# A three-part tower on one core: expert weights split ahead into DRAM, and expert blocks of 128 tokens

**Profile.** How to read it: one execution, slowest core, us unless ns; L and a number is a source line. 1 busy time by engine, 2 the same in 40 slices (tenths; PEclk the granted TensorE clock), 3 DMA queues, 4 the chain that set the end, 5 groups by cost and what they waited for, 6 DMA issues and landing times. The chain is left out here.

```text
span 833.4 us, 20739 instructions
## 1 busy us (share of the span) xinstructions
PE 742.6 (89%) x5903; PEld 667.9 (80%) x5903; DVE 618.9 (74%) x1345; ACT 540.1 (65%) x1190; POOL 478.4 (57%) x855
## 2 busy tenths in 40 slices
PE   4999999999968999999999723999979997999796
PEld 4999999999955666777677423999879997998796
DVE  3777777777746888888888385788758875887584
ACT  4777776666643666777776321887757784877482
POOL 3455555555542555555555346567667767776663
PEclk9999999999976999999999955999989998999898
DMA  6222222222000111111111143666656575667420
GB/s 161 90 77 76 76 77 83 81 80 81 25 1 2 41 41 40 45 40 39 39 39 46 45 168 132 207 231 225 204 186 196 205 230 197 218 223 250 134 71 0
DMA packets 70639, 91.74 MB, mean 110 GB/s; under 512 B 9009, under 2 KB 61488, under 8 KB 70608
## 3 DMA queue, kind: packets, MB, share of 16 engines
q1 hardware_dynamic: 62816, 77.77, 28.6%
q0 software_dynamic: 6976, 13.30, 5.0%
q10 hardware_dynamic: 816, 0.30, 0.1%
HBM read 82.15 MB, written 14.42 MB: 116 GB/s over the span
## 5 line engine op out<-in xcount | busy, mean ns | idle before, releaser
L151 DVE TENSOR_TENSOR w_lo<-w_in,w_hi 128x512 fp32r<-128x512 f32 x138 | 118.8, 864 | 0.0
L1138 ACT ACTIVATE hidden<-wide,b_cols 128x256 f32<-128x256 f32 x184 | 77.3, 472 | 53.4 <-PE wide L157 53.4
L155 PE MATMUL bank<-w_hi,hidden_hi 128*128 128x256 f32 x368 | 108.8, 296 | 0.0
L156 PE MATMUL bank<-w_lo,hidden_hi 128*128 128x256 f32 x368 | 106.7, 290 | 0.0
L157 PE MATMUL bank<-w_hi,hidden_lo 128*128 128x256 f32 x368 | 106.7, 290 | 0.0
L155 PE MATMUL wide<-slotT_hi,w_hi 128*128 128x256 f32 x368 | 105.1, 286 | 1.4 <-DVE slotT_lo L151 1.4
L156 PE MATMUL wide<-slotT_lo,w_hi 128*128 128x256 f32 x368 | 104.7, 285 | 0.0
L157 PE MATMUL wide<-slotT_hi,w_lo 128*128 128x256 f32 x368 | 104.7, 284 | 0.0
L807 DVE TENSOR_REDUCE neg_max<-wide 128x8 f32<-128x1024 f32 x64 | 78.1, 1223 | 10.2 <-PE wide L644 10.2
L1041 POOL DMA_INDIRECT out<-finished,scatter_ids x46 | 57.2, 1243 | 49.0 <-POOL scatter_ids L1038 34.2
L1018 POOL DMA_INDIRECT normed<-normed_rows,gather_ids x46 | 61.9, 1345 | 38.2 <-POOL gather_ids L1029 38.2
(11 more groups left out here) (207 smaller groups left out, 2254.1 us busy)
## 6 DMA issues: line engine op xcount, KB each, us to landing
w_in<-in_L_ffn_W SPq DMA_DIRECT2D x46, 1024.0 KB, 5.6
xin<-in_x SPq DMA_DIRECT2D x32, 512.0 KB, 3.5
residual_rows<-row SPq DMA_DIRECT2D x32, 128.0 KB, 1.7
normed_rows<-row SPq DMA_DIRECT2D x32, 128.0 KB, 1.7
b_rows<-in_L_ffn_b SPq DMA_DIRECT2D x23, 128.0 KB
w_in<-in_L_tok_W SPq DMA_DIRECT2D x4, 256.0 KB, 4.7
qT<-max_T SPq DMA_DIRECT2D x64, 4.0 KB, 1.7
normed<-normed_rows,gather_ids POOLq DMA_INDIRECT x46, 4.4
```

The lines of the kernel that those rows point to most:

```text
L151: return nc.vector.tensor_tensor(dst, src, hi_part.bitcast(fp32), ALU.subtract)
L155: nc.tensor.matmul(acc, a_hi, b_hi, start=first, stop=False)
L156: nc.tensor.matmul(acc, a_hi, b_lo, start=False, stop=False)
L1138: last = nc.scalar.activation(hidden[:, c, :], wide[:, p, (c % 2) * SLOT_TOKENS:(c % 2 + 1) * SLOT_TOKENS], ACT.Silu, bias=b1_cols[k][:, c ...
```

**Starting point.**

| | us |
|---|---|
| three runs, median | 832.47 |
| lowest, highest | 829.52, 833.45 |
| profiled execution (span) | 833.4 |

**Computes.**

```
h = tok_mixer(x)                                   # [32, 128, 256]
h = h + attention(layernorm(h))
n = layernorm(h)                                   # normed rows
gate = softmax(n @ Wg + bg); e = argmax(gate); w = gate[e]
h = h + w * (silu(n @ W1[e] + b1[e]) @ W2[e] + b2[e])
```

**Modification.** The host hands the weights over as 64 units of 128x512. In each step of the first two parts one unit is loaded (256 KB), split into high and low part by ACT and POOL, and both parts are stored to DRAM (512 KB). The FFN loads these split weights by expert, up to three experts at a time, into a ring in SBUF, with the biases broadcast over the partitions. The token rows lie in DRAM as one row of normed and residual values, so that one gather brings both; it runs up to six blocks ahead. The 23 slots become 39 blocks of 128 tokens. In both products the tokens are now stationary and the weights move: the first is 12 matmuls of 512 columns a block instead of 48 of 256 columns a slot, the second 24 of 256 columns a block instead of 48 a slot. The hidden values come out with tokens on the partitions, so eight transposes a block are added, DVE adds the first bias, and the SiLU is one activation of 128x1024. The stage is unrolled over all blocks, and PE reads the expert's place in the ring into a register for each block. Old code that the new lines replace is left out here.

```diff
-    normed_rows = nc.dram_tensor("normed_rows", [TOKENS, E], fp32, kind="Internal").ap()
-    residual_rows = nc.dram_tensor("residual_rows", [TOKENS, E], fp32, kind="Internal").ap()
+    token_rows = nc.dram_tensor("token_rows", [TOKENS, 2 * E], fp32, kind="Internal").ap()
+    w_split = nc.dram_tensor("w_split", [2, UNITS, P, UNIT], fp32, kind="Internal").ap()
...
+        unit_in = [sbf(f"unit_in{k}", [P, UNIT]) for k in range(2)]
+        unit_hi = [sbf(f"unit_hi{k}", [P, UNIT], fp32r) for k in range(2)]
+        unit_lo = [sbf(f"unit_lo{k}", [P, UNIT], fp32r) for k in range(2)]
...
+        def load_unit(sp, part, v):
+            b, use, k = v
+            wait(sp, unit_lo_done[part], b - 1)
+            sp.dma_start(unit_in[k][:, :], w_units[b + part * B]).then_inc(unit_loaded[part][k], 16)
+
+        def split_unit_high(act, part, v):
+            b, use, k = v
+            act.wait_ge(unit_loaded[part][k], 16 * use + 16)
+            if not isinstance(use, int) or use > 0:
+                act.wait_ge(unit_stored[part][k], 32 * use)
+            nc.scalar.copy(unit_hi[k][:, :], unit_in[k][:, :]).then_inc(unit_hi_done[part], 1)
+
+        def split_unit_low(gp, part, v):
+            b, use, k = v
+            wait_alone(gp, unit_hi_done[part], b + 1)
+            gp.tensor_tensor(unit_lo[k][:, :], unit_in[k][:, :], unit_hi[k][:, :].bitcast(fp32),
+                             ALU.subtract).then_inc(unit_lo_done[part], 1)
+
+        def store_unit(sp, part, v):
+            b, use, k = v
+            wait(sp, unit_lo_done[part], b + 1)
+            for n, half in enumerate((unit_hi, unit_lo)):
+                sp.dma_start(w_split[n, b + part * B], half[k][:, :].bitcast(fp32)).then_inc(unit_stored[part][k], 16)
...
+                    if v := visit(i, u, 3, B):
+                        store_unit(sp, 0, v)
+                    if v := visit(i, u, 1, B):
+                        load_unit(sp, 0, v)
+
+                run_steps(sp, B, LAG1, step)
+                for k in range(2):
+                    sp.wait_ge(unit_stored[0][k], 32 * (B // 2))
...
+                    if v := visit(i, u, 2, B):
+                        split_unit_low(gp, 0, v)
...
+                    if v := visit(i, u, 2, B):
+                        split_unit_high(act, 0, v)
...
-                        wait_alone(sp, h2_ready, b + 1)
-                        sp.dma_start(residual_rows[bass.ds(b * P, P), :], row[k][:, 1, :]).then_inc(row_stored[k], 16)
                         wait_alone(sp, xn2_ready, b + 1)
-                        sp.dma_start(normed_rows[bass.ds(b * P, P), :], row[k][:, 0, :]).then_inc(row_stored[k], 16)
+                        sp.dma_start(token_rows[bass.ds(b * P, P), :], row[k][:, :, :].rearrange("p a e -> p (a e)")).then_inc(row_stored[k], 16)
+                    if v := visit(i, u, 3, B, UNROLL2):
+                        store_unit(sp, 1, v)
+                    if v := visit(i, u, 1, B, UNROLL2):
+                        load_unit(sp, 1, v)
 
                 run_steps(sp, B, LAG2, step, UNROLL2)
+                for k in range(2):
+                    sp.wait_ge(unit_stored[1][k], 32 * (B // 2))
...
+                    if v := visit(i, u, 2, B, UNROLL2):
+                        split_unit_low(gp, 1, v)
...
+                    if v := visit(i, u, 2, B, UNROLL2):
+                        split_unit_high(act, 1, v)
...
+        RING, LOOK = 3, 6
+        W2_AT = KC * HID
+        w_ring = sb("w_ring", [P, RING, 2, W_COLS], fp32r)
+        b1_ring = sb("b1_ring", [P, RING, HID])
+        b2_ring = sb("b2_ring", [P, RING, E])
+        rows_in = [sb(f"rows_in{j}", [P, 2 * E]) for j in range(LOOK)]
+        slotT_hi, slotT_lo = pair("slotT_hi", [P, KC, P], fp32r), pair("slotT_lo", [P, KC, P], fp32r)
+        pre, hidden = pair("pre", [P, HID]), pair("hidden", [P, HID])
+        hidden_hi, hidden_lo = pair("hidden_hi", [P, HC, P], fp32r), pair("hidden_lo", [P, HC, P], fp32r)
...
+        HALF = HID // 2
+        up_ps = [wide[:, 2 * k:2 * k + 2, :] for k in range(2)]
+        hiddenT_ps, down_ps, slot_ps = [bank[0], bank[1]], bank[2], bank[3]
...
+                def load(e):
+                    r, units = e % RING, slice(e * E_UNITS, (e + 1) * E_UNITS)
+                    for n in range(2):
+                        sp.dma_start(w_ring[:, r, n, :].rearrange("p (u c) -> p u c", c=UNIT).bitcast(fp32),
+                                     w_split[n, units].rearrange("u p c -> p u c")).then_inc(ring_loaded[r], 16)
+                    sp.dma_start(b1_ring[:, r, :], b1[e].partition_broadcast(P)).then_inc(ring_loaded[r], 16)
+                    sp.dma_start(b2_ring[:, r, :], b2[e].partition_broadcast(P)).then_inc(ring_loaded[r], 16)
+
+                def announce(e):
+                    sp.wait_ge(ring_loaded[e % RING], 64 * (e // RING + 1))
+                    sp.sem_inc(experts_ready, 1)
+
+                for e in range(RING):
+                    load(e)
+                for e in range(RING):
+                    announce(e)
+                sp.wait_ge(experts_known, 1)
+                for e in range(RING, NE):
+                    end = sp.value_load(expert_end[0:1, e - RING:e - RING + 1], min_val=1, max_val=BLOCKS + 1)
+                    sp.wait_ge(finished_ready, end)
+                    load(e)
+                    announce(e)
...
+                def gather(s):
+                    j = s % LOOK
+                    gp.indirect_dma_start(out=rows_in[j][:, :], out_offset=None, in_=token_rows,
+                                          in_offset=bass.IndirectOffsetOnAxis(ap=row_id[:, s:s + 1], axis=0),
+                                          bounds_check=TOKENS - 1, oob_is_err=False).then_inc(gathered[j], 16)
+
+                for s in range(LOOK):
+                    gather(s)
+                for s in range(BLOCKS):
+                    gp.wait_ge(finished_ready, s + 2)
+                    gp.indirect_dma_start(out=out_rows, in_=finished[s % 2][:, :], in_offset=None,
+                                          out_offset=bass.IndirectOffsetOnAxis(ap=row_id[:, s:s + 1], axis=0),
+                                          bounds_check=TOKENS - 1, oob_is_err=False).then_inc(scattered[s % 2], 16)
+                    if s + LOOK < BLOCKS:
+                        gather(s + LOOK)
                 for k in range(2):
-                    for m in range(SUBS):
...
+                def slot_transposes(s):
+                    pe.wait_ge(gathered[s % LOOK], 16 * (s // LOOK + 1))
+                    wait(pe, slotT_lo_ready, s)
+                    for c in range(KC):
+                        last = nc.tensor.transpose(slot_ps[:, c * P:(c + 1) * P], rows_in[s % LOOK][:, c * P:(c + 1) * P], ident[:, :])
+                    last.then_inc(slotT_ready, 1)
+
+                def up(s, ring):
+                    k = s % 2
+                    pe.wait_ge(slotT_lo_ready, s + 1)
+                    wait(pe, pre_ready, 2 * (s - 1))
+                    for half in range(2):
+                        for c in range(KC):
+                            cols = slice(c * HID + half * HALF, c * HID + (half + 1) * HALF)
+                            last = split_products(up_ps[k][:, half, :], slotT_hi[k][:, c, :], slotT_lo[k][:, c, :],
+                                                  w_ring[:, ring, 0, cols], w_ring[:, ring, 1, cols], c == 0, c == KC - 1)
+                        last.then_inc(up_ready, 1)
+
+                def hidden_transposes(s):
+                    pe.wait_ge(silu_done, s + 1)
+                    for half in range(2):
+                        wait(pe, hidden_lo_ready, 2 * (s - 1) + half + 1)
+                        for c in range(HC // 2):
+                            at = half * HALF + c * P
+                            last = nc.tensor.transpose(hiddenT_ps[half][:, c * P:(c + 1) * P], hidden[s % 2][:, at:at + P], ident[:, :])
+                        last.then_inc(hiddenT_ready, 1)
+
+                def down(s, ring):
+                    k = s % 2
+                    wait(pe, plus_b2_ready, s)
+                    for c in range(HC):
+                        if c % (HC // 2) == 0:
+                            pe.wait_ge(hidden_lo_ready, 2 * s + c // (HC // 2) + 1)
+                        cols = slice(W2_AT + c * E, W2_AT + (c + 1) * E)
+                        last = split_products(down_ps[:, 0:E], hidden_hi[k][:, c, :], hidden_lo[k][:, c, :],
+                                              w_ring[:, ring, 0, cols], w_ring[:, ring, 1, cols], c == 0, c == HC - 1)
+                    last.then_inc(down_ready, 1)
+
+                slot_transposes(0)
+                pe.wait_ge(experts_known, 1)
+                rings = []
+                for s in range(BLOCKS + 2):
+                    if s < BLOCKS:
+                        need = pe.value_load(block_need[0:1, s:s + 1], min_val=1, max_val=NE)
+                        rings.append(pe.value_load(block_ring[0:1, s:s + 1], min_val=0, max_val=RING - 1))
```

(173 more changed lines are left out.)

221 lines of the change are left out of this document (32 added, 189 removed).

**Effect.** Slower: a run takes 3.6% more time than it did.

The changed kernel takes 862.0 us in the median against 831.6 us: a ratio of 1.0356, 95% interval 1.0306 to 1.0405. It is slower, where 826 us and a gain were forecast. The profiled executions took 833.4 and 858.1 us.

| stretch | before | after | difference |
|---|---|---|---|
| start to the last `qkv_all` write (mixer) | 241.9 | 281.8 | +39.9 |
| to the last `logits` write (attention) | 238.9 | 255.4 | +16.5 |
| to the first product of the FFN (routing) | 37.5 | 34.8 | -2.7 |
| to the last `finished` row (FFN) | 307.5 | 275.7 | -31.8 |
| to the end | 7.6 | 10.4 | +2.8 |

The account below looks back on a forecast made before the run. TensorE was taken to bound the FFN and the mixer. From 832 us, minus 29 (FFN), plus 16 and 4 (attention) and 3 (mixer), came 826 us, range 798 to 853; chances faster 0.50, same 0.15, slower 0.35.

Parts of the forecast that it names:

- The mixer keeps TensorE as its bound and adds 3 us.: Mixer: TensorE still sets the pace, and the last store at the barrier adds 3 us.
- The FFN gains 29 us: FFN: 39 blocks at 6.75 to 7.1 us plus about 8 us drain, 271 to 285 us, a gain of 22 to 36.
- Attention loses 20 us, 16 of them because POOL becomes the bound, 4 by queued bytes.: Attention: POOL's 1.35 us subtraction exceeds about 0.9 us slack, 0.5 us a step, 16 us; queueing ahead of row maxima, perhaps 4.
- The strongest way to the other side: Attention: row maxima wait behind three quarters of a megabyte each step, 42 us instead of 20; FFN blocks take 7.2; about 853 us.

**Why the prediction was wrong.**

The measured cause: in the mixer the new stores stood ahead of the x loads in the sync engine's in-order queue and waited for POOL's subtraction at the end of its step. That tied each x load to the end of POOL's work and closed a loop of 16.4 us over two steps, where PE needs 13.7 us; the mixer's end moved from 241.9 to 281.8 us. With those transfers two steps later in the queue, and nothing else changed, it came at 242.3 us and the kernel took 817.2 us instead of 862.0, against 831.9 for the kernel before.

- *"The mixer keeps TensorE as its bound and adds 3 us."* This is the step that failed: the mixer took 40 us more. The forecast added up busy times, and by those there was room: before the change PE was 100% busy, ACT 71%, POOL 52%, and with all the new work and 198 GB/s of DMA traffic the mixer does run at 6.83 us a step. What was not followed is which semaphore each DMA in the queue waits for, and what stands behind it. Neither the bytes nor the wait alone cost the time. With the mixer's stores cut to 4 KB the mixer still ended at 280.7 us. In the kernel before, x loads that waited for POOL's last instruction of the step left the time at 832.4 us: that loop was estimated at 12.9 us, under PE's two steps, and the loads landed about 1.5 us before PE read them. In the changed kernel POOL's part of the loop is longer by 1.3 us and the queue's by 1.8 us, and the rows reach PE 0.5 us later; together they carry it over the limit.
- *The FFN gains 29 us* (blocks of 6.75 us, 271 to 285 us in all). Right: blocks of 6.71 us, 275.7 us, a gain of 31.8 us. Pace of the matmuls times their number was enough, because PE waited for no gather, and for experts' weights only 7.7 us in all, 4.6 of them at once.
- *Attention loses 20 us, 16 of them because POOL becomes the bound, 4 by queued bytes.* The stretch grew by 16.5 us, which looks near, but some of that is the granted clock: 30.2 us of attention ran at 0.5 in the profiled execution after and 23.9 us before. At a granted clock of 1.00 a step took 7.05 us against 6.64, some 13 us over 32 steps. About a third of it was order: the row maxima were issued 2.2 us after they were ready, and with the unit transfers moved behind them a step took 6.91 us. With the stores cut to 4 KB instead it took 6.96 us, so bytes were at most a small part. The other two thirds, some 9 us, fit the mechanism that was forecast: with the order mended POOL waits for nothing but ScalarE's cast, 0.79 us a step where it was 1.71 before, and its own step is the whole step. The forecast of 16 us for this was too high, and no run left the subtraction out to show it.
- *The strongest way to the other side*, 853 us, had transfers waiting behind other transfers, which is near the cause, but it counted bytes, and in attention alone. The range ended there and missed.

The Trainium skill, "DMA: Bandwidth & Descriptors", section "Issuing engines are not separate DMA queues", says that starting DMAs from several engines saves only the sequencer time of their issue, usually small beside the transfer. For one DMA the traces agree: 0.51 to 0.62 us from one issue to the next, where the unit transfers land after 2.1 to 3.2 us in the median. But four issues in a row put a 4 KB transfer, which itself lands in 2.2 us, 2.2 us late. The same page's "Rules for kernel authors" advise to issue a DMA early and wait late; here the x loads, issued 9.0 us instead of 4.4 us before PE reads their rows, took 39.5 us off the mixer.

With the mixer's transfers two steps later in the queue and attention's unit transfers behind the row maxima, the change is a gain: 807.8 us, 0.9734 of the time before.

**What to carry to other kernels.**

When a change adds transfers to a queue, write down for each DMA in it the semaphore that it waits for, and ask what stands behind it; a transfer that feeds the bottleneck must not stand behind a wait for the end of another engine's step. Then close the loop: from issue through landing and every engine back to the next issue of the same buffer, and compare it with the bottleneck's time for as many steps as there are buffers. Free engine time and free bandwidth do not show in that sum.

**What the runs showed of the hardware.**

In the rows shown here, a DMA that follows another directly in the sync engine's queue mostly started 0.51 to 0.62 us after it, though its row shows a length of 0.33 to 0.41 us. The 16 DMA engines at a busy share of 0.59 and 198 GB/s delayed the x loads little: they landed after 3.9 us in the median, 3.5 us at 0.23, and cost PE nothing.

While PE waited 4.6 us for weights in the FFN (until 682.6 us), the granted clock fell from 1.00 (2.4 GHz) to 0.5 (1.2 GHz); it stayed there from 681.0 to 687.9 us. The 512-column matmuls started 0.43 us apart in that stretch, and 0.23 us apart at 1.00.

A broadcast of one bias vector to 128 partitions (512 KB) held the issuing queue 4.3 to 7.3 us, against 1.0 us for two loads of 2 MB issued into an idle queue. But every broadcast was issued behind such loads, and two loads of 2 MB behind a broadcast held the queue 6.6 us, so how much of this is the broadcast and how much the transfers still under way is not shown:

```profile
537.67 1.03 SPq L1008 DMA_DIRECT2D w_ring<-w_split  x2
538.74 4.25 SPq L1010 DMA_DIRECT2D b_ring<-in_L_ffn_b  x1
...
543.75 6.60 SPq L1008 DMA_DIRECT2D w_ring<-w_split  x2
...
563.17 7.33 SPq L1010 DMA_DIRECT2D b_ring<-in_L_ffn_b  x1
```
